# Mamba-style mixer between two low-rank mixtures: order of TensorE's products within a tile

## What was changed

The wide products of a tile (hid of the next tile, then the gate) stand in one run; states, diagonal products, transposes of the next tile's hid and carried products follow. The first half of the gate moves from bank pair P to the first bank of X, which the states and the carried products use after it; the transposes move from X to P. ScalarE takes the second tap after all exponentials and the product with D after the gate silus. VectorE makes hid_dt of the next tile at the end of a tile, and scores of the first head ahead of the convolution. GpSimd makes the decayed hid_dt ahead of adding the state part. The transfer of the gate weights is issued ahead of the rows of running sums. The first transposes have places of their own in the opening.

```diff
         t_full, t_free = o_full, o_free
         l_full, l_free = family("tail")
 
-        PT = {"R": (0, 0), "P": (2, 2), "X": (3, 3), "D": (1, 1)}
+        PT = {"R": (0, 0), "P": (3, 2), "X": (3, 2), "D": (1, 1)}
         PL = {"R": (0, 0), "P": (2, 2), "X": (2, 2), "D": (4, 4)}
 
...
-            seen[b, i] += PT[b][i] * TILES - (1 if b == "P" else 0)
+            seen[b, i] += PT[b][i] * TILES - (2 if b == "P" else 0)
+
+        STAGE = {"next": (("P", 0, 0), ("P", 1, 0)), "gate": (("X", 0, 0), ("P", 0, 1)),
+                 "states": (("X", 0, 1), ("X", 1, 0)), "diag": (("D", 0, 0), ("D", 1, 0)),
+                 "tok": (("P", 0, 2), ("P", 1, 1)), "yoff": (("X", 0, 2), ("X", 1, 1))}
+
+        def place(stage, h, last=False):
+
+            b, i, k = STAGE[stage][h]
+            return b, i, 0 if last and stage == "gate" else k
+
+        def out_of(stage, h):
+            b, i, _ = STAGE[stage][h]
+            return BANKS[b][:, i]
+
...
             def tile(t, s, g, first, end, last, opening=False):
-                def fill(b, i, k):
-
-                    pe.wait_ge(t_free[b][i], BASE[b][i] + PT[b][i] * t + k)
-
-                def hid_tok(b):
-                    pe.wait_ge(hid_ok, 2 * t + b + 1)
-                    fill("X", b, 0)
+                def tokens(dst, u, b):
+                    pe.wait_ge(hid_ok, 2 * u + b + 1)
                     for c in range(NCH):
                         k = (b * NCH + c) * P
-                        mm = pe.transpose(psX[:, b, c * P:(c + 1) * P], hidT[:, k:k + P], ident[:])
-                    mm.then_inc(t_full["X"][b], 1)
+                        mm = pe.transpose(dst[:, c * P:(c + 1) * P], hidT[:, k:k + P], ident[:])
+                    return mm
 
                 def hid_next(b):
                     if b == 0:
                         pe.wait_ge(wth_lo, t + 2)
-                    fill("P", b, 0)
-                    project(psP[:, b], WTh, b).then_inc(t_full["P"][b], 1)
-
-                gk = 0 if last else 1
+                    may_fill(pe, "next", b, t)
+                    project(out_of("next", b), WTh, b).then_inc(full_sem("next", b), 1)
 
                 def gate(b):
                     if b == 0:
                         pe.wait_ge(wtg_lo, t + 1)
-                    fill("P", b, gk)
-                    project(psP[:, b], WTg, b).then_inc(t_full["P"][b], 1)
+                    may_fill(pe, "gate", b, t, last)
+                    project(out_of("gate", b), WTg, b).then_inc(full_sem("gate", b), 1)
 
                 def chunk_states(b):
                     pe.wait_ge(xd_ok, XD0 + 2 * t + b + 1)
-                    fill("X", b, 1)
+                    may_fill(pe, "states", b, t)
                     for c in range(NCH - 1):
                         mm = pe.matmul(psX[:, b, c * P:(c + 1) * P], BTok[:, b * NCH + c], XD[:, b, c],
                                        start=True, stop=True)
-                    mm.then_inc(t_full["X"][b], 1)
-
-                if not last:
-                    hid_next(0)
-                if opening:
-                    hid_next(1)
-                hid_tok(0)
-                hid_tok(1)
-                if opening:
-                    b_by_token()
-                    gate(0)
-                    by_token("dctok", dtS[5], dc_ok, 0)
-                    by_token("dctok", dtS[5], dc_ok, 1)
-                    gate(1)
-                    group_products()
-                    chunk_ends()
-                elif not last:
-                    hid_next(1)
-                if last:
-                    gate(0)
-                chunk_states(0)
-                chunk_states(1)
-                if not last and not opening:
-                    gate(0)
-                if not opening:
-                    gate(1)
-                for b in range(NB):
-
-
-                    fill("D", b, 0)
+                    mm.then_inc(full_sem("states", b), 1)
+
+                def diagonal(b):
+                    may_fill(pe, "diag", b, t)
                     for h in range(2):
                         pe.wait_ge(m_ok[h], 2 * t + b + 1)
                     for c in range(NCH):
@@ -675,14 +676,46 @@
                             rows = slice(h * HP, (h + 1) * HP)
                             mm = pe.matmul(psD[rows, b, c * P:(c + 1) * P], HC[:, b * NCH + c, rows],
                                            LM[:, h, b, c], start=True, stop=True)
-                    mm.then_inc(t_full["D"][b], 1)
-                for b in range(NB):
-                    fill("X", b, 2)
+                    mm.then_inc(full_sem("diag", b), 1)
+
+                def hid_tok(b):
+                    may_fill(pe, "tok", b, t)
+                    tokens(out_of("tok", b), t + 1, b).then_inc(full_sem("tok", b), 1)
+
+                def carried(b):
+                    may_fill(pe, "yoff", b, t)
                     for c in range(NCH - 1):
                         k = (b * NCH + c + 1) * P
                         mm = pe.matmul(psX[:, b, c * P:(c + 1) * P], ST[:, b, c], CT[:, k:k + P],
                                        start=True, stop=True)
-                    mm.then_inc(t_full["X"][b], 1)
+                    mm.then_inc(full_sem("yoff", b), 1)
+
+                if not last:
+                    hid_next(0)
+                    hid_next(1)
+                if opening:
+                    for b in range(NB):
+                        ready(pe, f"tok{b}")
+                        tokens(bank(f"tok{b}"), 0, b).then_inc(o_full["X"][b], 1)
+                    b_by_token()
+                    gate(0)
+                    by_token("dctok", dtS[5], dc_ok, 0)
+                    by_token("dctok", dtS[5], dc_ok, 1)
+                    gate(1)
+                    chunk_ends()
+                    group_products()
+                else:
+                    gate(0)
+                    gate(1)
+                chunk_states(0)
+                chunk_states(1)
+                diagonal(0)
+                diagonal(1)
+                if not last:
+                    hid_tok(0)
+                    hid_tok(1)
+                carried(0)
+                carried(1)
 
...
@@ -1008,8 +1041,9 @@
                 def tap_next(b):
                     if not last:
                         act.wait_ge(dh_ok, t + 1)
-                        act.wait_ge(t_full["X"][b], BASE["X"][b] + 3 * t + 1)
-                        act.wait_ge(t_full["P"][b], BASE["P"][b] + 2 * t + 1)
+                        if opening:
+                            full(act, f"tok{b}")
+                        filled(act, "next", b, t)
                         tap(hidT[:, b * S:(b + 1) * S], psP[:, b], t + 1, True).then_inc(tap_ok, 1)
...
                 def gate(b):
-                    act.wait_ge(t_full["P"][b], BASE["P"][b] + 2 * t + gk + 1)
-                    act.activation(sg[:, b * S:(b + 1) * S], psP[:, b], ACT.Silu).then_inc(t_free["P"][b], 1)
+                    filled(act, "gate", b, t, last)
+                    act.activation(sg[:, b * S:(b + 1) * S], out_of("gate", b), ACT.Silu
+                                   ).then_inc(empty_sem("gate", b), 1)
...
                     share_hi(g, 1, 0)
                 decay_exp(0, 0)
                 decay_exp(0, 1)
+                decay_exp(1, 0)
                 if not opening:
                     tap_next(0)
-                decay_exp(1, 0)
+                decay_exp(1, 1)
+                decay_in()
                 if not opening:
                     tap_next(1)
-                decay_exp(1, 1)
-                decay_in()
                 if not last:
                     act.wait_ge(rawh_in, 16 * (t + 3))
                     apart(act)
                     hi(raw_h, WTh, wth_hi)
                     for b in range(NB):
-                        act.wait_ge(t_free["P"][b], BASE["P"][b] + 2 * t + 1)
+                        emptied(act, "next", b, t)
                         act.activation(hidT[:, b * S:(b + 1) * S], hidT[:, b * S:(b + 1) * S], ACT.Silu
                                        ).then_inc(hid_ok, 1)
-                    if not end:
-                        d_hid(t + 1, s + 1)
                 act.wait_ge(y_step, Y0 + 4 * t - 2)
                 gate(0)
                 act.wait_ge(rawo_in, 16 * (t + 1))
@@ -1082,6 +1113,8 @@
                                WOr[:, bass.ds(s, 1), :].rearrange("p a t -> p (a t)"), ACT.Copy,
                                scale=gw[:, bass.ds(t, 1)]).then_inc(wo_hi, 1)
                 gate(1)
+                if not last and not end:
+                    d_hid(t + 1, s + 1)
                 if not last:
                     act.wait_ge(rawg_in, 16 * (t + 2))
                     apart(act)
...
+                def by_time(u, b, src, done):
+
+                    by_head = lambda a: a.rearrange("p c (h q) -> p c h q", h=2)
+                    ch = slice(b * NCH, (b + 1) * NCH)
```

(168 more changed lines are left out.)

## The computation

```python
h = x * rsqrt(mean(x * x) + EPS) * norm_w
proj = einsum('bsd,od->bso', h, in_proj_w)        # gate | hid, B, C | dt
hBC = silu(causal_conv(hBC, conv_w, conv_b))      # 4 taps
dt = softplus(dt + dt_bias)
hid_dt = hid * dt[..., None]
A_cs = cumsum(A * dt, axis=-1)                    # in each chunk
L = exp(segsum(A * dt))                           # lower triangle
M = einsum('bcihn,bcjhn->bcijh', C, B) * L
Y_diag = einsum('bcijh,bcjhp->bcihp', M, hid_dt)
states = einsum('bclhn,bhcl,bclhp->bchpn', B, decay_states, hid_dt)
prev_states = einsum('bhij,bjhpn->bihpn', decay_chunk, states_cat)[:, :-1]
Y_off = einsum('bclhn,bchpn,bhcl->bclhp', C, prev_states, exp(A_cs))
y = (Y_diag + Y_off + Dp * hid) * silu(gate)
y = y * rsqrt(group_mean(y * y) + EPS) * gnorm_w
x = x + einsum('bsd,od->bso', y, out_proj_w)
```

## Baseline

| | |
|---|---|
| time, median of 3 runs | 1629.95 us (1628.92 to 1630.99) |
| profiled execution: its time, its span | 1625.83 us, 1623.9 us |
| granted TensorE clock, mean | 0.997 of full speed |
| busy: TensorE (PE), VectorE (DVE), ScalarE (ACT), GpSimd (POOL) | 98%, 75%, 69%, 53% of the span |
| chain of waits that ended last, share of TensorE | 93% |
| largest idle time of TensorE put down to one releaser | 4.9 us (gate products behind VectorE's convolution) |
| ScalarE's copy for the output products (L997), mean | 631 ns |

### Profiler output for the unedited kernel

How to read it: one execution, slowest core, us unless ns; L and a number is a source line. 1 busy time by engine, 2 the same in 40 slices (tenths; PEclk the granted TensorE clock), 3 DMA queues, 4 the chain that set the end, 5 groups by cost and what they waited for, 6 DMA issues and landing times.

```text
span 1623.9 us, 35775 instructions
## 1 busy us (share of the span) xinstructions
PE 1598.4 (98%) x9704; PEld 1344.6 (83%) x9704; DVE 1224.1 (75%) x2334; ACT 1113.3 (69%) x2179; POOL 854.6 (53%) x560
## 2 busy tenths in 40 slices
PE   8989999999999999999999999999999999999998
PEld 7778888888888888888888888888888888888876
DVE  7888865887668874888748896588857887488855
ACT  6878935887278853888448882688627885388933
POOL 3167831777137760577507773277714776067820
PEclk9999999999999999999999999999999999999999
DMA  3254302443034420444014430244203432044301
GB/s 111 62 166 152 123 7 85 133 126 111 14 104 141 132 63 14 149 119 150 21 57 132 139 121 18 90 124 140 86 13 112 147 119 61 14 152 134 105 14 52
DMA packets 71996, 154.86 MB, mean 95 GB/s; under 512 B 8960, under 2 KB 25472, under 8 KB 71936
## 3 DMA queue, kind: packets, MB, share of 16 engines
q1 hardware_dynamic: 71936, 154.22, 30.6%
HBM read 151.57 MB, written 2.62 MB: 95 GB/s over the span
## 4 chain that ended last, share of the span: by engine, by line
PE 93%; DVE 3%; ACT 2%; issue 1%; DMA 1%; POOL 0%; DVEq 0%; SPq 0%; ACTq 0%; POOLq 0%
PE psP L448 47%; PE psD L739 21%; PE psD L676 7%; PE psX L683 6%; PE psX L639 5%; PE psX L618 3%; PE psR L456 1%; DVE hidT L1291 1%; PE psP L470 1%; DMA cs_rows<-running_sums 0%; PE psX L760 0%; ACT normed_first L821 0%; PE psX L463 0%; ACT residual L821 0%; PE psR L436 0%
## 5 line engine op out<-in xcount | busy, mean ns | idle before, releaser
L448 PE MATMUL psP<-hT_hi,wt_hid 128*128 128x512 f32 x1008 | 344.5, 403 | 0.0
L448 PE MATMUL psP<-hT_hi,wt_gate 128*128 128x512 f32 x1024 | 332.4, 395 | 4.9 <-DVE hidT L1291 4.9
L739 PE MATMUL psD<-wo_hi,yg_split 128*128 128x512 f32 x1024 | 327.2, 394 | 0.0
L1021 ACT ACTIVATE scores<-scores,neg_cs_tok 128x128 f32<-128x128 f32 x1024 | 319.0, 390 | 0.8
L1291 DVE SCALAR_TENSOR_TENSOR hidT<-psP,conv_w,hidT 128x511 f32<-128x511 f32 x378 | 282.0, 748 | 39.1 <-ACT hidT L807 14.5
L1675 POOL TENSOR_SCALAR_AFFINE_SELECT scores<-cs_rows 128x1024 f32<-128x1024 f32 x128 | 152.5, 1213 | 252.9 <-PE psD L676 193.4
L997 ACT ACTIVATE yg_split<-yg 128x512 fp32r<-128x512 f32 x128 | 79.9, 631 | 279.6 <-PE psD L739 225.0
L1706 POOL TENSOR_TENSOR hid_dt_decay<-hid_dt,decay_tok 128x384 f32<-128x384 f32 x128 | 104.0, 833 | 291.8 <-DVE hid_dt L1452 250.5
L448 PEld LDWEIGHTS psP<-hT_hi,wt_gate 128*128 128x128 f32 x1024 | 192.4, 188 | 44.6 <-DVE hidT L1291 3.2
L739 PEld LDWEIGHTS psD<-wo_hi,yg_split 128*128 128x128 f32 x1024 | 193.4, 189 | 41.5 <-DVE yg_split L1419 1.2
L448 PEld LDWEIGHTS psP<-hT_hi,wt_hid 128*128 128x128 f32 x1008 | 189.5, 188 | 37.3
(11 more groups left out here) (211 smaller groups left out, 2820.4 us busy)
## 6 DMA issues: line engine op xcount, KB each, us to landing
cs_rows<-running_sums SPq DMA_DIRECT2D x128, 512.0 KB, 5.3
decay_rows<-running_sums SPq DMA_DIRECT2D x128, 192.0 KB, 3.4
raw_hid<-in_in_proj_t SPq DMA_DIRECT2D x66, 256.0 KB, 2.6
raw_gate<-in_in_proj_t SPq DMA_DIRECT2D x64, 256.0 KB, 5.6
wo_raw<-in_out_proj_t SPq DMA_DIRECT2D x64, 256.0 KB, 3.0
residual<-in_x SPq DMA_DIRECT2D x4, 512.0 KB, 5.2
raw_b<-in_in_proj_t SPq DMA_DIRECT2D x8, 256.0 KB, 2.7
raw_c<-in_in_proj_t SPq DMA_DIRECT2D x8, 256.0 KB, 2.8
```

The lines of the kernel that those rows point to most:

```text
L448: last = pe.matmul(dst, w, h[:, a, cols], start=(n == 0), stop=(n == 3 * KD - 1))
L739: mm = pe.matmul(psD[:, m % 2], y, w[:, kt], start=(hf == 0 and n == 0), stop=(hf == 1 and n == 11))
L1021: last_i = act.activation(LM[:, h, b, c], LM[:, h, b, c], ACT.Exp, bias=nct[:, k, bass.ds(2 * t + h, 1)])
```

## Forecast, written ahead of the run

TensorE was taken to set the time (busy 98% of the span, 93% of the chain of waits). Middle tiles +17, closing tiles +13, first tiles and opening -4 summed to +26 us: 1656 us, range 1622 to 1682.

## Timing with the edit

Run time went up by 2.2%.

The changed kernel takes 1663.61 us (median of 4, 1661.04 to 1668.11) against 1629.43 us before: ratio 1.0215, 95% interval 1.0186 to 1.0243, 34 us slower.

What follows compares the result with a forecast made beforehand.

Steps and rivals of the forecast that it cites:

- fewer switches between narrow and wide products: TensorE, every tile: three switches of about 0.1 us become one, minus 0.2 us a tile, 13 us over 64 tiles.
- the states wait for the gate silu: Middle tiles: state products wait for ScalarE's gate silu in their bank, so diagonal products start 0.35 us later than before.
- closing tiles take 1.6 us more: 8 closing tiles: two output copies of 0.63 us on ScalarE precede the exponentials, +1.6 us each.
- first tiles and the opening give 4 us back: 8 first tiles, whose masks do not wait for a previous tile, and the opening: -4 us.
- +17: 48 middle tiles at +0.35 us each, from the state products' wait for the gate silu.
- +13: 8 closing tiles at +1.6 us each, from ScalarE's output copies ahead of the exponentials.
- -4: 8 first tiles and the opening together, in us.
- The strongest rival named: ScalarE's chain some 0.5 us shorter, silu done when wide run ends, only switches change: about 1617 us; faster given 0.2.

## Afterwards

### Why the prediction had the right time and a wrong account of it

The prediction gave 1656 us (range 1622 to 1682) and slower with a chance of 0.75, for a kernel that took 1663.61: direction and size came out. The account behind the size did not.

**The cause of the loss.** The kernel lost 34 us (1629.43 to 1663.61), and 36.6 of the 42 us between the two profiled spans lie in seven tiles, those that close a group. There VectorE makes two low halves for the output products, then the scores of one head, and only then the convolution whose bank the second gate half must have. TensorE waits 3.0 us for it. Its granted clock falls to 0.50 (1.2 GHz) towards the end of that wait, and in five of the seven tiles it stays there for all twelve wide products behind it, which take 5.28 us instead of about 2.7. Some 21 of the 36.6 us are the wait itself, and most of the rest is the half clock. With the two halves moved behind the carry of the states, closing tiles fall from 22.7 to 16.8 us and the kernel to 1637.28 us. That run shows the cause; the prediction did not have it.

**Why VectorE was late.** In the changed order GpSimd makes its decayed product ahead of the state part, so that the state part and the gated product follow each other just as VectorE's halves run. These read two operands in SBUF, and each half waited until a GpSimd product had ended: 5.15 us for two, where they take 1.29 with GpSimd idle. Before, only one product of GpSimd ran beside the pair, which took 1.29 us in four of the seven closing tiles and 2.93 in three. The convolution began 4.9 to 6.1 us after the first wide product of such a tile, and in the changed kernel it begins 8.9 us after it. With only GpSimd's gated product held back until the halves were made, the pair took 2.95 us, TensorE's wait fell from 3.0 to 0.8 us, its clock stayed at 1.00, and the kernel took 1640.35 us. The Trainium skill, "SBUF — State Buffer", section "Who interferes with whom", says that a VectorE instruction with two SBUF inputs contends with a GpSimd instruction that reads SBUF, and that the shared pair of ports is an exclusive lock; the durations 5.15, 2.95 and 1.29 us agree. Which of the two is held does not follow from the starts alone: in every closing tile of the kernel before GpSimd's product starts 0.28 us ahead of the pair, yet in four of the seven it is GpSimd's that is long (3.27 us against 2.06).

**Step: fewer switches between narrow and wide products save 0.2 us a tile, 13 us in all.** Right in sign, too large. With the first gate half in a bank that the states do not need, a middle tile took 16.51 us against 16.63 before: 0.12 us, about 8 us over 64 tiles. The wide products of a tile did get shorter, 11.00 us instead of 11.32, but the narrow groups took 5.52 us instead of 5.30, since those that follow each other have a price of their own. State products reach the next group after 1.43 us when they do not wait (1.25 us ahead of a wide group before), transposes after 0.93 us (0.79 before, ahead of a wide group).

**Step: the states wait for the gate silu, and a middle tile takes 0.35 us more.** The mechanism is there and was mis-sized. The wait for the silu costs 0.27 us a tile (16.78 against 16.51 with the bank moved), and net of the switches a middle tile is 0.15 us longer than before. The 48 middle distances take 4.3 us more where 17 were forecast. The forecast let the silu end some 15.6 us after the diagonal products of the tile before and the next diagonal ones start 1.25 us behind it; measured were 15.2 and 1.58 us. Of the 0.4 us by which ScalarE's chain was shorter, 0.3 are its start: its table load comes 3.50 us after the diagonal products start, not 3.78. GpSimd's masks, which it waits for, run faster in the new order (1095 ns each in the profile, 1213 before). Why they do was not tested.

**Step: closing tiles take 1.6 us more, since ScalarE's two copies stand ahead of the exponentials.** Wrong in mechanism and size. The copies end at 581.97 us, and ScalarE then stands idle for 1.39 us until GpSimd's masks come, so they cost nothing:

```profile
580.83 1.14 ACT L1030 ACTIVATE yg_split<-yg 128x512 fp32r<-128x512 f32 x2
583.36 1.28 ACT L1055 ACT_TABLE_LOAD   x1 [1.39 <-POOL scores L1738]
```

The first seven closing tiles take 5.2 us more on average (36.6 over 7). The trace of the kernel before could have warned. Four of its seven closing tiles take 16.63 us like a middle one, copies and all. In the other three VectorE's pair of halves was 2.93 us long with the convolution behind it, and the gate already waited 0.24 us. VectorE's order in the closing tile was simply not followed through.

**Step: first tiles and the opening give 4 us back.** Right in sign, too large: the start is 1.5 us later and the seven tails 2.1 us shorter, 0.6 us back in sum.

In the profiled spans the forecast's terms of +17, +13 and -4 us measured +4.3 in the middle tiles, +38.5 in the eight closing ones (36.6, and 1.9 in the last group's) and -0.6 in the rest. So 13 us too much stood against 25 too little, and 3 more were missing. The total was near because the errors partly cancel, which is luck. The strongest rival named, about 1617 us, needed the wait for the silu gone; with that wait and the late convolution both taken away the kernel took 1625.3 us, 0.2% under the kernel before.

### What to carry to other kernels

Go through the odd tiles of a loop (first, closing, last) engine by engine: an edit that cost next to nothing in 48 middle tiles lost 5 us in each of seven closing ones, on an engine (VectorE) that is 77% busy and not the bottleneck. When the order on GpSimd moves, look at which VectorE instructions with two SBUF operands now run beside it, and allow for each of them to wait for the rest of the GpSimd product. A wait of TensorE of about 3 us may cost nearly twice its length: in five of these seven tiles the slower clock behind it took 2.5 us more.

### What the runs showed of the hardware

- In the closing tile a wait of 3.02 us was followed by 5.2 us at a granted clock of 0.50; a wait of 0.8 us in the same place left it at 1.00. The Trainium skill, "TensorE: Matmul & The Clock Gate", section "What's actually happening" of Part 1, describes a gate that passes a part of the clock's pulses; half of them, as here, is 1.2 of 2.4 GHz. Which waits are followed by a drop, and for how long, is not told by their length alone. At the last tile's first gate product TensorE waited 2.51 us in the run with the halves moved behind the carry, and 2.50 us in the run with GpSimd's gated product held back. The next 2.6 us had a clock of 0.50 in the first and of 1.00 in the second:

```profile
1544.80:1547.40 2.60, 2.60 (x6) 2.14 (x7) 2.60 (x2) 2.60 (x10) 2.37 (x2) 0.50 0.00 0
...
1547.50:1550.10 2.60, 2.58 (x11) 2.15 (x12) 2.60 (x2) 2.60 (x10) 2.37 (x2) 1.00 0.00 0
```

- Two VectorE instructions of 1.29 us in sum, which read two operands in SBUF, took 5.15 us beside two GpSimd products that followed each other, and 2.95 with one GpSimd product ahead of them. Where VectorE's pair kept its 1.29 us beside such a product, the product took 3.27 us instead of 2.06. Those that read PSUM and SBUF kept their length: the 378 instructions of the convolution of hid took 0.74 to 0.75 us each in the changed kernel, with GpSimd busy beside many of them.
